# Reading images as 112 rows for the statistics, output stores on ScalarE's queue, and two joints in another order: one core, a four-stage kernel

## The chip, the core and the metric

The kernel runs on one core of a Trainium2 chip. Its engines are TensorE (PE, with its weight loads PEld), VectorE (DVE), ScalarE (ACT), GpSimd (POOL) and SyncE (SP), which here only issues DMAs. The metric is device time in microseconds (us) of one launch, as a median of runs.

## The reference

The input `x` is 32 images of 56 x 56 x 64 float32 (3136 tokens of 64 channels, 784 KB an image). Cut to what matters:

```
x = x + conv3x3( sign( BN( GN(x) ) ), sign(W) * mean|W| )      # GN, BN: over all images
t = tokens(x)                                                  # 3136 x 64
t = t + attn( LN(t) )                                          # here a constant per head
t = t + stu( LN(t) )     # u: first 2048 / f tokens; FFT of 4096 points with 16 filters
                         # irfft( rfft(phi) * rfft(u) ), mixed by M (64 x 64); plus 3 taps
```

The normalisation of the convolution's input needs statistics over every image before the first sign can be taken, so each image is read twice.

## The kernel before

The work runs in four stages, one after the other, each a program of its own on every engine, tied by semaphores.

**Preparation.** All 32 images are read once for their statistics. `load_x` (L454) loads one image into one of four slots of `xs` (the tile `shared`) as 98 rows of 32 tokens; `turn_x` (L658) turns it with 16 PE transposes, four to a PSUM bank, and `count` (L1035) takes `bn_stats` of each bank on DVE. Slots 0 to 3 of the last round hold images 0 to 3, which the next stage uses where they lie. Between images, PE also computes filter spectra (`filters_r`, L668) and mixes the matrices M (`mix_branches`, L679), whose results ACT and POOL split into bfloat16 parts. Every fourth image DVE copies four results (`keep_round`, L1030).

**Convolution and first transform.** A pipeline over images: sign, convolution, residual, layer norm, and a transform over the row index (`transform_a`, L751). `store_t2` (L493) writes the new tokens to `t2_dram`; `store_spec` (L498) writes the transform of two images at a time to `spec_dram`, which is laid out by frequency plane v (32 planes of 128 rows x 2048 columns, 64 columns an image).

**Frequency planes.** A loop over v = 0 to 31, two half steps each. SP loads a plane (`load_sa`, L545) into one of two slots of `sa`; PE transforms it (`transform_r`, L830), DVE copies it out with transposes (`copy_x`, L1174), PE multiplies (`products`, L857), makes the kernels of a later plane (`next_kernel`, L895) and transforms back (`inverse_f2`, L874); ACT copies to `zr` and `store_z` (L559) writes eight DMAs a plane to `inv_dram`.

**Last transform.** For 16 groups of two images: `load_group` (L612) loads a group of `inv_dram` (2 MB) into one of four slots of `zv`, and `load_t2` (L585) the tokens of later images into `res`; `inverse_v` (L938) transforms on PE, `add` (L1215) adds on DVE, `store_group` (L625) writes two images to the output. Images 8 to 11 are loaded in the stage before (`res_ahead`).

All these DMAs are issued by SP in the order of its program, each behind the wait in front of it. The joint from the second to the third stage (L514 to L536) loads the first 30 images of plane 0, stores the last two images' transforms plane 0 first, loads their columns of plane 0, stores the other 31 planes in eight DMAs, waits for all of it, and only then begins the loop, whose first load is plane 1. The joint to the last stage (L593 to L610) mixes the last `store_z` with eight `load_t2` and loads the first group in three pieces (planes 0 to 15, 16 to 30, 31) as these are stored:

```python
if k == 2:
    for slot in range(2):
        sp.wait_ge(zr_stored[slot], 128 * ((VLO - slot) // 2))
    load_first_group(0, VLO // 2)
    load_first_group(VLO // 2, VLO // 2 - 1)
```

## Time and profile before

| | |
|---|---|
| median of 3 runs (lowest to highest) | 1325.23 us (1324.75 to 1327.68) |
| the profiled execution: its own time, its span | 1316.39 us, 1314.6 us |
| PE, DVE, ACT, POOL busy, share of the span | 79%, 62%, 44%, 21% |
| DMA, mean rate over the span | 208 GB/s |
| granted TensorE clock, mean | 0.906 |

The span is the time from the first to the last instruction of the profiled execution. The granted clock is a share of TensorE's full speed (1.00 is 2.4 GHz, 0.50 is 1.2 GHz). The DMA share is the mean busy share of the core's 16 DMA engines. In rows of the timeline, SPq stands for a DMA issue on SP's queue, and the bracket at the end gives how long the engine was idle before the row and what ended that.

### The profile page before, as it was taken

To read this page: it belongs to the slowest core of one execution; us is meant where nothing else is said; L and a number is where in the kernel's file an instruction comes from. 1 tells how busy PE (TensorE), PEld (TensorE's weight loads), DVE (VectorE), ACT (ScalarE), POOL (GpSimd) and SP (SyncE) were. 2 spreads that over 40 slices of the span, in tenths; PEclk is the share of its full clock that TensorE was granted. 3 is DMA by queue.
4 is the path that set the end of the run, shared out by engine and by line. 5 is a ranking of instruction groups with operands and counts; after the bars stand their busy time and mean duration, and the time that the engine had idled before them with its cause. 6 is when DMAs were issued, how large, how long until landed. Compare 5 with 4: busy or idle time off the path is not lost.

```text
span 1314.6 us, 35441 instructions
## 1 busy us (share of the span) xinstructions
PE 1041.0 (79%) x14578; PEld 694.6 (53%) x14578; DVE 809.9 (62%) x1231; ACT 584.9 (44%) x906; POOL 273.0 (21%) x75
## 2 busy tenths in 40 slices
PE   1577689899999999855999999999999509755544
PEld 0554577677767777523566666666666203211111
DVE  4457878898989988643566666666666206433323
ACT  1036257777777777522555555555555300000000
POOL 1026125566566665610000000000000000000000
PEclk9797789999999999987999999999999759877667
DMA  9888634988888888665776767767675989999996
GB/s 212 210 214 199 198 98 121 240 206 228 219 219 234 221 218 222 156 125 165 187 185 157 170 169 170 180 159 172 164 174 129 249 147 376 347 320 325 310 296 247
DMA packets 176544, 274.07 MB, mean 208 GB/s; under 512 B 16808, under 2 KB 154424, under 8 KB 154744
## 3 DMA queue, kind: packets, MB, share of 16 engines
q1 hardware_dynamic: 175036, 269.81, 76.3%
q10 hardware_dynamic: 1394, 2.51, 0.6%
q8 instruction: 99, 1.62, 0.5%
q14 instruction: 15, 0.12, 0.0%
HBM read 152.07 MB, written 120.21 MB: 207 GB/s over the span
## 4 chain that ended last, share of the span: by engine, by line
PE 53%; DMA 29%; SPq 6%; ACT 5%; issue 4%; DVE 3%; ACTq 0%; DVEq 0%
PE psum L870 10%; PE psum L844 9%; PE psum L730 8%; DMA zv<-inv_r_store 8%; PE psum L788 7%; DMA shared<-in_x 7%; DMA t_store<-x 6%; PE psum L891 5%; PE psum L946 4%; PE psum L759 4%; PE psum L772 3%; DMA out_dram<-res_odd 3%; SPq L564 2%; ACT near L1318 2%; DMA out_dram<-res_ahead 2%
## 5 line engine op out<-in xcount | busy, mean ns | idle before, releaser
L946 PE MATMUL psum<-zv,idft_v_crop 128*98 128x512 f32 x256 | 140.2, 713 | 117.3 <-DMA zv<-inv_r_store 117.3
L1182 DVE STREAM_TRANSPOSE xd<-psum 128x512 f32<-128x512 f32 x256 | 160.8, 686 | 106.2 <-PE psum L844 106.2
L946 PEld LDWEIGHTS psum<-zv,idft_v_crop 128*98 128x98 f32 x256 | 50.0, 201 | 208.4 <-issue 163.1
L788 PE MATMUL psum<-bits,conv_same 128*128 128x196 bf16 x768 | 143.4, 254 | 10.3 <-ACT convc L1347 10.3
L844 PE MATMUL psum<-sa,dft_rv 64*32 64x512 f32 x2048 | 126.9, 602 | 24.3 <-DMA sa<-spec_a_store 24.3
L788 PE MATMUL psum<-near,conv_next 128*128 128x196 bf16 x768 | 143.1, 254 | 0.0
L759 PE MATMUL psum<-u,dft_a_crop 98*128 98x512 f32 x256 | 127.2, 623 | 18.2 <-ACT spec_a L1338 18.0
L1457 POOL TENSOR_TENSOR u<-x,mean 98x2048 f32<-98x2048 f32 x32 | 116.0, 3623 | 106.9 <-DVE mean L1156 106.9
L1447 POOL TENSOR_TENSOR u<-u,rstd 98x2048 f32<-98x2048 f32 x32 | 116.0, 3624 | 90.1 <-DVE rstd L1147 90.1
L730 PE MATMUL psum<-y_parts,x_parts 105*64 105x128 bf16 x4096 | 127.3, 220 | 1.0 <-issue 1.0
L1389 ACT COPY zr<-psum 128x512 f32<-128x512 f32 x128 | 68.8, 589 | 123.5 <-PE psum L891 113.1
L730 PEld LDWEIGHTS psum<-y_parts,x_parts 105*64 105x64 bf16 x4096 | 119.5, 110 | 6.0 <-issue 6.0
L1347 ACT ACTIVATE convc<-psum,conv_bias,conv_scale 128x392 f32<-128x392 f32 x128 | 86.3, 680 | 58.7 <-PE psum L788 58.7
L1379 ACT COPY pr<-psum 128x512 f32<-128x512 f32 x128 | 75.0, 586 | 58.5 <-PE psum L870 56.4
L1113 DVE TENSOR_SCALAR bits<-psum,bin_scale,bin_thr 128x392 bf16<-128x392 f32 x128 | 81.7, 680 | 29.3 <-PE psum L748 27.6
L665 PE MATMUL psum<-ident,shared 98*128 98x98 f32 x512 | 61.5, 285 | 48.0 <-DMA shared<-in_x 33.7
L1230 DVE TENSOR_TENSOR shared<-psum,shared 98x512 f32<-98x512 f32 x48 | 33.0, 691 | 104.9 <-PE psum L946 64.2
L1045 DVE BATCH_NORM_STATS2 stats<-psum 128x6 f32<-128x392 f32 x128 | 64.9, 548 | 39.9 <-PE psum L665 39.2
L1139 DVE TENSOR_TENSOR x<-psum,shared 98x512 f32<-98x512 f32 x128 | 80.9, 672 | 13.3 <-PE psum L772 12.0
L665 PEld LDWEIGHTS psum<-ident,shared 98*128 98x128 f32 x512 | 55.3, 165 | 61.5 <-issue 32.3
L1230 DVE TENSOR_TENSOR res_odd<-psum,res_odd 98x512 f32<-98x512 f32 x64 | 44.2, 692 | 67.9 <-DMA res_odd<-t_store 53.5
L1338 ACT COPY spec_a<-psum 128x512 f32<-128x512 f32 x128 | 72.2, 587 | 26.1 <-PE psum L759 25.3
(140 smaller groups left out, 1565.1 us busy)
## 6 DMA issues: line engine op xcount, KB each, us to landing
shared<-in_x SPq DMA_DIRECT2D x60, 784.0 KB
inv_r_store<-zr SPq DMA_DIRECT2D x256, 128.0 KB, 2.9
sa<-spec_a_store SPq DMA_DIRECT2D x31, 1024.0 KB, 6.1
spec_a_store<-spec_a SPq DMA_DIRECT2D x60, 512.0 KB, 9.2
zv<-inv_r_store SPq DMA_DIRECT2D x15, 2048.0 KB, 34.5
t_store<-x SPq DMA_DIRECT2D x32, 784.0 KB
res_odd<-t_store SPq DMA_DIRECT2D x16, 784.0 KB
out_dram<-res_odd SPq DMA_DIRECT2D x16, 784.0 KB
```

What stands on the lines that cost most here:

```text
L665: last = nc.tensor.transpose(psum[:, n, m * A:(m + 1) * A], xs[0:A, k, rp * P:(rp + 1) * P], ident[0:A, 0:A])
L730: last = nc.tensor.matmul(psum[g * C:(g + 1) * C, bank + q // 4, (q % 4) * P:(q % 4 + 1) * P].rearrange("p (s n) -> p s n", s=2), x_parts[ ...
L759: nc.tensor.matmul(psum[:, 6 + n % 2, :], dft_a_crop[0:A, n, :], u[0:A, (k - 5) % 4, n * BANKF:(n + 1) * BANKF], start=True, stop=True).th ...
L788: last = nc.tensor.matmul(psum[:, 2 + n % 2, g * TB // 2:(g + 1) * TB // 2].rearrange("p (q a) -> p q a", q=4), taps[:, ky, :], window(til ...
L844: last = nc.tensor.matmul(psum[q * R:(q + 1) * R, 2 * i + s, :].rearrange("p (b c) -> p b c", c=C // 2), dft_rv[s * C:(s + 1) * C, k % 2, ...
L870: last = nc.tensor.matmul(psum[s * C:(s + 1) * C, 6 + n % 2, m * C:(m + 1) * C], xd[:, k % 2, s, f2 // 2, :, f2 % 2], gk[k // 2][:, s, (k ...
L946: nc.tensor.matmul(psum[0:A, m % 8, :], idft_v_crop[:, n, :], zv[:, g, 8 * n:8 * n + 8, h, :], start=True, stop=True).then_inc(v_inverse, 1)
L1113: nc.vector.tensor_scalar(window(bits, k % 2, PW + 4 * n, 0, A), psum[:, n % 2, 0:TB].rearrange("p (q a) -> p q a", a=A), bin_scale[:, bas ...
L1182: last = nc.vector.transpose(xd[:, k % 2, s, :, i * B + 16 * h:i * B + 16 * h + 16, :].rearrange("p w b o -> p b w o"), psum[:, 2 * i + s, ...
L1347: nc.scalar.activation(out, psum[:, 2 + n % 2, 0:CHUNK].rearrange("p (q a) -> p q a", q=8), ACT.Identity, bias=conv_bias[:, n // 2:n // 2 ...
L1447: nc.gpsimd.tensor_tensor(part, part, per_token(rstd, k % 2), ALU.mult).then_inc(u_ready, 1)
L1457: nc.gpsimd.tensor_tensor(u[0:A, (k - 2) % 4, :].rearrange("p (r d) -> p r d", d=C), x1[0:A, k % 2, :].rearrange("p (r d) -> p r d", d=C), ...
```

## The change

- **Preparation.** 28 of the 32 image loads read the image as 112 rows of 28 tokens; the turn takes 14 transposes of 112 columns, spread 4, 4, 3, 3 over the four banks, and `bn_stats` reads 448 or 336 columns a bank. The last round (images 0 to 3) stays at 98 rows, and is taken out of the loops for that.
- **Joint to the planes.** The last two images' transforms are stored for planes 0 and 1 first; then SP issues the first 30 images of plane 1, then the last columns of planes 0 and 1, then the other stores in three parts (planes 2 and 3; 4 to 15; 16 to 31). It waits for planes 2 and 3 alone before the loop, and for the rest ahead of the loads of images 8 to 11. PE's transform of plane 1 and DVE's copies of it go behind plane 0's products and kernels.
- **Joint to the last transform.** Two `load_t2` instead of four go between the last `store_z`, none behind the second plane, two behind all `store_z`; then one wait for every plane, and the first group is loaded whole. The other four `load_t2` go behind the loads of groups 1 and 2. `zr` becomes two tiles so that the slot of group 3 covers other tiles than before.
- **Stores.** `store_group` moves from SP to ACT, which has nothing else in the last stage.

```diff
+EVEN = 112
+EVEN_BLOCKS = (4, 4, 3, 3)
...
-                sp.dma_start(xs[0:A, k, :], one(x_rows, 4 * j + k).rearrange("o a n -> (o a) n")).then_inc(xin_loaded[k], 16)
+                if isinstance(j, int) and j == 0:
+                    sp.dma_start(xs[0:A, k, :], one(x_rows, 4 * j + k).rearrange("o a n -> (o a) n")).then_inc(xin_loaded[k], 16)
+                else:
+                    sp.dma_start(xs[0:EVEN, k, 0:T * C // EVEN], one(x_even_rows, 4 * j + k).rearrange("o a n -> (o a) n")).then_inc(xin_loaded[k], 16)
...
-            for first, n, stored in ((0, 1, spec_first), (1, VLO // 2 - 1, spec_stored[1]), (VLO // 2, VLO // 2, spec_stored[1])):
+            def store_last_spec(first, n, stored):
                 for q in range(4):
                     sp.dma_start(spec_dram[first:first + n, spec_rows(q), (B - 2) * C:B * C],
                                  spec_a[q * VLO + first:q * VLO + first + n, 1, :, :, :].rearrange("p r b d -> p r (b d)")).then_inc(stored, 16)
-                if first == 0:
-                    sp.wait_ge(spec_first, 64)
-                    sp.dma_start(sa[:, 0, (B - 2) * C:B * C], spec_dram[0, :, (B - 2) * C:B * C]).then_inc(sa_last, 16)
+
+            store_last_spec(0, 2, spec_first)
             for k in range(2):
                 sp.wait_ge(t2_stored[k], 16 * B // 2)
-                sp.wait_ge(spec_stored[k], 64 * (B // 4 + k))
+            load_dft_rv(0, 1)
+            sp.dma_start(sa[:, 1, 0:(B - 2) * C], spec_dram[1, :, 0:(B - 2) * C]).then_inc(sa_loaded[1], 16)
+            sp.wait_ge(spec_first, 64)
+            for k in range(2):
+                sp.dma_start(sa[:, k, (B - 2) * C:B * C], spec_dram[k, :, (B - 2) * C:B * C]).then_inc(sa_last[k], 16)
+            store_last_spec(2, 2, spec_second)
+            store_last_spec(4, VLO // 2 - 4, spec_stored[1])
+            store_last_spec(VLO // 2, VLO // 2, spec_stored[1])
+            sp.wait_ge(spec_second, 64)
...
+                    sp.wait_ge(spec_stored[1], 64 * (B // 4 + 1))
                     for ahead in range(4):
...
-                if k < 2:
-                    sp.wait_ge(prod_done, 4 * (VLO - 2 + 2 * k))
-                    for image in range(4 * k, 4 * k + 4):
+                if k == 0:
+                    sp.wait_ge(prod_done, 4 * (VLO - 2))
+                    for image in range(2):
                         load_t2(0, image)
-                if k == 2:
-                    for slot in range(2):
-                        sp.wait_ge(zr_stored[slot], 128 * ((VLO - slot) // 2))
-                    load_first_group(0, VLO // 2)
-                    load_first_group(VLO // 2, VLO // 2 - 1)
-            sp.wait_ge(zr_stored[1], 128 * VLO // 2)
-            load_first_group(VLO - 1, 1)
+            for image in range(2, 4):
+                load_t2(0, image)
+            for slot in range(2):
+                sp.wait_ge(zr_stored[slot], 128 * VLO // 2)
...
+                if isinstance(j, int) and j == 0 and g >= 1:
+                    if g == 1:
+                        sp.wait_ge(prod_done, 4 * VLO)
+                    for image in range(4 if g == 1 else 2 * g + 2, 2 * g + 4 if g < 3 else 8):
+                        load_t2(0, image)
...
-                    store_group(j - 1 if g < 2 else j, (g - 2) % 4)
...
-                    for m in range(4):
-                        rp = 4 * n + m
-                        last = nc.tensor.transpose(psum[:, n, m * A:(m + 1) * A], xs[0:A, k, rp * P:(rp + 1) * P], ident[0:A, 0:A])
+                        for m in range(EVEN_BLOCKS[n]):
+                            rp = sum(EVEN_BLOCKS[:n]) + m
+                            last = nc.tensor.transpose(psum[:, n, m * EVEN:(m + 1) * EVEN], xs[0:EVEN, k, rp * P:(rp + 1) * P], ident[0:EVEN, 0:EVEN])
...
                 for h in range(2):
-                    if live(j, k, -1):
+                    if live(j, k, -1) and 4 * j + k > 0:
                         transform_r(*((j, k + 1) if k < 3 else (j + 1, 0)), h)
...
                         next_kernel(j, k, h, 1)
+                    if 4 * j + k == 0:
+                        transform_r(0, 1, h)
...
+                    if at_first:
+                        copy_x(0, 1, h)
...
+            def store_group(j, g):
+                for h in range(2):
+                    k = 2 * g + h
+                    act.wait_ge(summed, 32 * j + 4 * k + 4)
+                    act.dma_start(one(out_rows, 8 * j + k).rearrange("o a n -> (o a) n"), res(j, k)).then_inc(out_stored[k], 16)
```

## Rows read from the trace of the kernel before

**Rows 1.** Waits of PE: total us, times, the longest in us.

```profile
PE psum L946 <- DMA zv<-inv_r_store: 117.3, 13, 39.9
...
PE psum L665 <- DMA shared<-in_x: 33.7, 18, 13.2
...
PE psum L844 <- DMA sa<-spec_a_store: 24.3, 2, 22.2
```

**Rows 2.** Timeline of PE in the preparation: start, us, what, [idle before].

```profile
86.39 1.56 PE L665 MATMUL psum<-ident,shared 98*128 98x98 f32 x16 [0.24 <-DMA shared<-in_x]
...
90.37 1.57 PE L665 MATMUL psum<-ident,shared 98*128 98x98 f32 x16 [0.52 <-DMA shared<-in_x]
```

**Rows 3.** Windows: stretch, length, busy us of five engines, clock, DMA share, GB/s.

```profile
72.00:88.00 16.00, 12.22 (x153) 9.41 (x152) 9.50 (x24) 6.60 (x9) 2.14 (x1) 1.00 0.90 215
...
132.00:143.00 11.00, 7.78 (x66) 7.15 (x64) 11.00 (x22) 5.63 (x1) 5.34 (x1) 0.84 0.89 278
...
1088.00:1096.00 8.00, 8.00 (x17) 2.87 (x17) 5.53 (x8) 0.00 (x0) 0.00 (x0) 0.85 1.01 434
```

**Rows 4.** Timeline of DVE, the copy of the fifth round in the preparation.

```profile
116.48 9.04 DVE L1033 COPY moments<-round_moments 128x8 f32 x1
```

**Rows 5.** Timeline of POOL, the instruction that was running then.

```profile
114.58 10.92 POOL L1429 TENSOR_TENSOR mix<-mix,x_parts 105x4096 f32<-105x4096 f32 x1 [4.14 <-ACT x_parts L1283]
```

**Rows 6.** Timeline of PE at the joint to the planes.

```profile
579.79 1.95 PE L844 MATMUL psum<-sa,dft_rv 64*32 64x512 f32 x32 [2.08 <-DMA sa<-spec_a_store]
...
604.99 3.67 PE L844 MATMUL psum<-sa,dft_rv 64*32 64x512 f32 x32 [22.24 <-DMA sa<-spec_a_store]
...
618.42 1.95 PE L844 MATMUL psum<-sa,dft_rv 64*32 64x512 f32 x32
```

**Rows 7.** Timeline of SP's queue at that joint: issue start, us spent issuing.

```profile
572.66 3.33 SPq L528 DMA_DIRECT2D spec_a_store<-spec_a  x4
577.61 0.33 SPq L532 DMA_DIRECT2D sa<-spec_a_store  x1
577.98 15.35 SPq L528 DMA_DIRECT2D spec_a_store<-spec_a  x8
...
599.70 0.43 SPq L549 DMA_DIRECT2D sa<-spec_a_store  x1
```

**Rows 8.** Window while those last stores run.

```profile
584.00:596.00 12.00, 0.00 (x0) 0.00 (x0) 0.00 (x0) 0.00 (x0) 0.00 (x0) 0.55 0.76 111
```

**Rows 9.** Timeline of PE at the joint to the last transform.

```profile
1040.00 1.99 PE L891 MATMUL psum<-prt,idft 64*64 64x512 f32 x8 [8.68 <-DMA idft<-table_idft_f]
...
1085.95 14.47 PE L946 MATMUL psum<-zv,idft_v_crop 128*98 128x512 f32 x28 [39.86 <-DMA zv<-inv_r_store]
```

**Rows 10.** Timeline of SP's queue at that joint.

```profile
1026.27 13.31 SPq L564 DMA_DIRECT2D inv_r_store<-zr  x8
1039.63 1.93 SPq L578 DMA_DIRECT2D res_odd<-t_store  x4
...
1058.31 3.52 SPq L574 DMA_DIRECT2D zv<-inv_r_store  x8
1061.88 15.72 SPq L564 DMA_DIRECT2D inv_r_store<-zr  x8
```

**Rows 11.** Windows: one of that joint, three of the last transform.

```profile
1060.00:1080.00 20.00, 0.00 (x0) 0.00 (x0) 0.00 (x0) 0.00 (x0) 0.00 (x0) 0.50 0.98 131
...
1100.00:1116.00 16.00, 15.87 (x37) 5.78 (x35) 12.89 (x20) 0.00 (x0) 0.00 (x0) 1.00 0.95 347
...
1208.00:1254.00 46.00, 29.35 (x48) 10.22 (x48) 16.60 (x24) 0.00 (x0) 0.00 (x0) 0.72 0.94 319
1254.00:1300.00 46.00, 25.09 (x40) 8.90 (x41) 12.85 (x19) 0.00 (x0) 0.00 (x0) 0.67 0.88 294
```

**Rows 12.** Waits of SP's queue: for output stores to land, and for sums.

```profile
SPq L578 <- DMA out_dram<-res_odd: 61.6, 12, 13.3
SPq L629 <- DVE res_odd L1230: 40.4, 9, 13.3
```

More of the change, by code:

```diff
@@ L581, in step @@
                 for part, behind in ((load_sa, 0), (load_idft, 2)):
-                    if live(j, k, behind) and not (part is load_sa and isinstance(j, int) and 4 * j + k == 0):
+                    if live(j, k, behind) and not (part is load_sa and isinstance(j, int) and 4 * j + k < 2):
                         part(j, k)
@@ L623, in load_group @@
                         load_t2(j, k)
-            def store_group(j, g):
-                for h in range(2):
-                    k = 2 * g + h
-                    sp.wait_ge(summed, 32 * j + 4 * k + 4)
-                    sp.dma_start(one(out_rows, 8 * j + k).rearrange("o a n -> (o a) n"), res(j, k)).then_inc(out_stored[k], 16)
-            for g in range(4):
-                load_group(0, g)
-            for g in range(2):
-                store_group(0, g)
-            for g in range(4):
-                load_group(1, g)
-                store_group(0 if g < 2 else 1, (g - 2) % 4)
+            for j in range(2):
+                for g in range(4):
+                    load_group(j, g)
             with sp.Fori(2, B // 8) as j:
@@ L640, in _ @@
                     load_group(j, g)
-                    store_group(j - 1 if g < 2 else j, (g - 2) % 4)
-            for g in range(2, 4):
-                store_group(B // 8 - 1, g)
             for k in range(8):
@@ L662, in turn_x @@
                     due(pe, x_counted, 16 * i + 4 * k + n - 3)
-                    for m in range(4):
-                        rp = 4 * n + m
-                        last = nc.tensor.transpose(psum[:, n, m * A:(m + 1) * A], xs[0:A, k, rp * P:(rp + 1) * P], ident[0:A, 0:A])
+                    if isinstance(i, int) and i == B // 4 - 1:
+                        for m in range(4):
+                            rp = 4 * n + m
+                            last = nc.tensor.transpose(psum[:, n, m * A:(m + 1) * A], xs[0:A, k, rp * P:(rp + 1) * P], ident[0:A, 0:A])
+                    else:
+                        for m in range(EVEN_BLOCKS[n]):
+                            rp = sum(EVEN_BLOCKS[:n]) + m
+                            last = nc.tensor.transpose(psum[:, n, m * EVEN:(m + 1) * EVEN], xs[0:EVEN, k, rp * P:(rp + 1) * P], ident[0:EVEN, 0:EVEN])
                     last.then_inc(x_transposed, 1)
@@ L698, in _ @@
                 mix_branches(n)
-            with pe.Fori(5, B // 4) as i:
+            with pe.Fori(5, B // 4 - 1) as i:
                 for k in range(4):
                     turn_x(i, k)
+            for k in range(4):
+                turn_x(B // 4 - 1, k)
             pe.wait_ge(mix_copied, 2 * C // 8)
@@ L836, in transform_r @@
                 due(pe, xd_ready, 4 * v + 2 * h)
-                if h == 1 and isinstance(j, int) and v == 0:
-                    pe.wait_ge(sa_last, 16)
+                if h == 1 and isinstance(j, int) and v < 2:
+                    pe.wait_ge(sa_last[v], 16)
                 for i in range(2):
@@ L1052, in _ @@
             count(0, True)
-            with dve.Fori(1, B // 4) as i:
+            with dve.Fori(1, B // 4 - 1) as i:
                 count(i, False)
+            count(B // 4 - 1, False)
             dve.wait_ge(x_counted, 4 * B)
@@ L1196, in step @@
             def step(j, k):
+                at_first = isinstance(j, int) and 4 * j + k == 0
                 for h in range(2):
-                    if live(j, k, -1):
+                    if live(j, k, -1) and not at_first:
                         copy_x(*((j, k + 1) if k < 3 else (j + 1, 0)), h)
@@ L1412, in _ @@
             rounds(act, step, 1, 1, B // 4 - 1)
+            def store_group(j, g):
[3 more added lines that the diff above has]
+                    act.dma_start(one(out_rows, 8 * j + k).rearrange("o a n -> (o a) n"), res(j, k)).then_inc(out_stored[k], 16)
+            for j in range(2):
+                for g in range(4):
+                    store_group(j, g)
+            with act.Fori(2, B // 8) as j:
+                for g in range(4):
+                    store_group(j, g)
         @block.gpsimd
```

28 lines of the change are left out of this document (12 added, 16 removed).

## Prediction

> **What bounds the kernel now.** I read the waits of PE first, then for each place that they name the timelines of PE and of SP's queue and the windows around it. The two long compute stages keep PE nearly full, and the change doesn't touch them; PE's large waits lie elsewhere: 117.3 us for groups of the last transform, the longest 39.9; 33.7 us for images in the preparation; 24.3 us for planes, nearly all in one wait of 22.2 [rows 1]. So what counts is the preparation, two joints and the last stage, each limited by DMA.
>
> In the preparation the reader sees a pace: images 13 and 14 are turned 3.98 us apart, and PE is idle 0.52 us of that, so PE alone would need 3.46 [rows 2]. DMA shows a share of 0.90 at 215 GB/s, against 1.01 and 434 GB/s where loads of 128 rows run [rows 3]. A share of 0.875 is 14 of 16 engines, and 98 rows are 14 times 7. In the same shape, though, the rate was 278 GB/s at 0.89 over 132 to 143 us [rows 3]: 14 engines don't always move the same.
>
> In the joint to the planes PE stands still from about 582.7 to 604.99 us [rows 6]. SP meanwhile issues stores for 15.35 us, and plane 1's load only at 599.70 [rows 7]. The stores run at 111 GB/s [rows 8].
>
> In the joint to the last transform PE stands still for 39.86 us up to 1085.95 [rows 9]. Two things are late in SP's order: the second block of four token loads goes out at 1039.63, after 13.31 us of issuing behind the first, and the last plane's stores, issued at 1061.88, lie behind the eight pieces of the first group [rows 10]. These pieces, 15 or 16 rows each, run at 131 GB/s with a share of 0.98 [rows 11]; 128-row loads of the same data run at 434 [rows 3]. From there on DMA is full at 319 GB/s [rows 11].
>
> **Part 1, 112 rows.** With 16 engines instead of 14, an image takes 7/8 of its time if each engine keeps its pace. 3.98 becomes 3.48, which PE's 3.46 just allows: 0.50 us for each of the eight images with mixing. Elsewhere 803 KB at 215 GB/s is 3.73 us, so 0.47. Up to image 19 that is about 20 x 0.48 = 9.6 us. After it the gain stops. DVE's copy of the fifth round takes 9.04 us [rows 4], until POOL's instruction ends at 125.5 [rows 5]; that instruction starts when the mixing ends, so both move forward together, and DVE's 11 images behind them set the end; about 1 us more can come from the last load. Bounds: nothing, if a common limit sets 215 GB/s (the 278 says that the limit isn't the number of engines alone); 18 us, if the 12 images outside the mixing reach 7/8 of 803 KB at 278, 2.5 us (12 x 1.2 plus 8 x 0.5). I take 8, near the plain 7/8. Turn and statistics cost nothing: 14 x 112 columns are the 16 x 98, and PE's 0.50 us idle per image hides an uneven bank; without that cover it would be some 0.1 us an image. The unrolled last round adds no work.
>
> The Trainium skill (DMA: Bandwidth & Descriptors, "Why a DMA increments its semaphore by 16 and not by 1") says that the number of engines is the largest divisor up to 16 of the row counts on both sides: 14 for 98, 16 for 112. The share of 0.90 agrees [rows 3]. By it alone, without the PE limit, part 1 would be 10 us. The same rule speaks against the next part: a store of two planes would run on two engines.
>
> **Part 2, joint to the planes.** Plane 1's transform needs 30 images that are long stored, and two more columns. These loads now go out at about 577, into a DMA that is nearly idle there. The first stores carry two planes instead of one: four of them are issued in 3.33 us from 572.66, and SP goes on 1.6 us later [rows 7]. 131 KB more cost between 0.6 us (111 GB/s) and 9.4 (two engines at a sixteenth of it each); I take 2, since the wait is mostly latency. The second half of plane 0 then starts at about 582.5 instead of 579.79, plane 0's products at 586, and plane 1's transforms run among them until about 598: four blocks of work that were behind the stall.
>
> The stall moves to plane 2. Its load is issued behind the remaining stores, 1.97 MB at 111 GB/s = 17.7 us [rows 8], which start at about 580.5 behind plane 1's 1 MB (2.6 us): 601, plus 2 to 5 us for the small stores, plus 4 us for the load: 607 to 610. I take 608.5. Before, plane 2's transform began at 618.42 [rows 6]; the first transform after a stall takes 3.67 us at the low clock instead of 1.95, so 9.9 - 1.7 = 8, and I take 7.5. Bounds: 3 with the 9.4 us, 11 with no loss. The new wait for all stores stands ahead of the loads of images 8 to 11; behind it in the queue is plane 4, for which PE asks only about 12 us later, so it costs nothing; were the stores 12 us later than 606, each us would show.
>
> **Part 3, joint to the last transform.** With two token loads instead of four behind plane 28's stores, plane 31's table no longer waits until 1040.00 [rows 9]: I put it at 1030, 1.6 MB of tokens ending there instead of 3.2, which is when PE asks. A plane's stores are 1 MB, 5 us at a rate like the 215 GB/s [rows 3]: plane 29's end at about 1035; ACT's last copies wait for them and for PE's last two blocks (2 us each at the low clock [rows 9]) and end at about 1040; plane 31's stores land at 1046.5. Then two token loads (1.6 MB, 5.5 us, already issued) and the first group whole, 2.1 MB at 434 GB/s = 4.9 us plus latency: PE starts at about 1057, 29 us earlier. Not all of that is kept: at 1085.95 all eight token loads had landed, now four haven't; 3.2 MB at 319 GB/s are 10 us. That leaves 19; I take 18.5. Bounds: 12 (the last store lands at 1053) and 24.
>
> **Part 4, stores on ACT.** SP no longer waits for sums (40.4 us in one row) and its loads pass the stores; its waits for landed stores (61.6) [rows 12] should shrink. None of it is worth anything by itself while DMA is full: 76.4 MB are left to move from 1057 on, 239 us at 319 GB/s. I take 0, with what two mixed queues do to the rate as bounds: 294 GB/s [rows 11] makes 260 us, 20 worse; 347 [rows 11] makes 220, 19 better. The Trainium skill (the same page, "Issuing engines are not separate DMA queues") says that several issuing engines save only issue time. The full share agrees [rows 11], and the sum has 0 for it.
>
> **Sum.** 8 + 7.5 + 18.5 + 0 = 34 us. All stages follow one another on the path, so it is kept to the end. The profiled execution took 1316.4 us itself, which makes 1282; the median of the runs lies 8.8 above it, and 1325.2 - 34 = 1291.
>
> **Rivals.**
> - The images are not limited by engines: part 1 gives 0 to 2, and the time is 1298. For it: 278 GB/s at the same share [rows 3]. Against: the share at 14/16 throughout.
> - Plane 2 is as late as plane 1 was: the two-plane stores hold two engines, part 2 gives nothing, 1299. For it: stores from few partitions are slow already [rows 8]. Against: 10 us of room.
> - The last stage gains rate, 347 GB/s, as loads are no longer stuck behind stores: 1272. Against: before, the queue was full too.
> - The last stage loses rate as reads and writes mix in two queues, 294 GB/s: 1311.
> - Slower than before: the same mechanism, deeper. Stores that go out at once take turns with the loads, groups arrive late, and the rate falls below 76.4 MB / (239 + 34) = 280 GB/s. From there on it is slower; at 270 GB/s 1335. For it: nothing in the last stage but the 294 at its end, where little is left to load.
>
> **Chances.** Forecast 0.50, first rival 0.18, second 0.08, third 0.10, fourth 0.09, slower 0.03, and 0.02 that several bounds meet at about no change. The likeliest gives 1291. Bounds of parts 1 to 3 around it span 1272 to 1310; with the rivals 1273 to 1308 leaves out two in ten. A time within 0.2% is about what a measurement of this kernel can't tell from no change. Faster by more: 0.95; within: 0.02; slower: 0.03.
>
> **What would show it.** Right: a DMA share near 1.0 and 235 GB/s or more over the preparation's middle, and POOL's instruction of 10.92 us starting near 106 instead of 114.58 us; PE's wait for planes at plane 2, ending some 10 us before it now begins plane 2; no window near 131 GB/s in the last joint, PE's wait there near 20 us; a last stage of about 239 us behind PE's start. Wrong: an unchanged 215 GB/s at a share of 1.0 (rival one); a long landing of the first stores (rival two); a last stage over 250 us (the fourth), or over 273 (slower).

## The result, and the profile after

| | before | after |
|---|---|---|
| median (lowest to highest), 4 runs each, same chip | 1324.99 us (1321.01 to 1327.68) | 1260.15 us (1255.51 to 1264.21) |
| profiled execution: own time, span | 1316.39, 1314.6 us | 1262.59, 1260.8 us |
| first matmul of the convolution | 167.43 | 157.47 |
| last block of products in the planes | 1028.16 | 1016.31 |
| first matmul of the last transform | 1085.95 | 1048.06 |
| from there to the end of the span | 228.7 us | 212.7 us |

The ratio is 0.9512, with a 95% interval of 0.9467 to 0.9557: faster by 65 us, where 34 were forecast, and 13 us below the range's lower end (1273). Of the 53.8 us between the two spans, 10.0 come in the preparation, 1.9 up to the end of the planes, 26.0 in the joint to the last transform, and 15.9 in the last stage, which the sum had 10 us longer. (The ratios leave out the slower executions of a kernel, and of the runs below the profiled executions of three, the joint to the planes alone, tokens ahead of the groups, and 104 rows, were such slower ones, so their last stages read long.)

PE's waits in the changed kernel, as in [rows 1]: each of the three has shrunk, most in the first.

```profile
PE psum L956 <- DMA zv<-inv_r_store: 89.9, 12, 21.1
...
PE psum L670 <- DMA shared<-in_x: 17.5, 9, 8.1
...
PE psum L851 <- DMA sa<-spec_a_store: 12.3, 2, 6.7
```

The preparation, PE's timeline: the images are now 3.38 us apart, with no idle bracket ([rows 2] had 3.98, 0.52 of it idle).

```profile
77.39 1.56 PE L670 MATMUL psum<-ident,shared 112*128 112x112 f32 x14
...
80.77 1.56 PE L670 MATMUL psum<-ident,shared 112*128 112x112 f32 x14
```

The first two windows of [rows 3], after. From 72 to 88 us, where only images are loaded, the share is now full; per share the pace is what it was, 241 / 1.02 = 236 against 215 / 0.90 = 239. So two more engines work at the same pace. (The other window, the first row here, is no longer the same work: it now holds the end of the round of 98 rows and a store of 1680 KB.)

```profile
132.00:143.00 11.00, 7.98 (x60) 7.29 (x58) 8.74 (x23) 0.37 (x1) 0.00 (x0) 0.75 0.79 270
72.00:88.00 16.00, 15.30 (x105) 8.67 (x103) 9.97 (x26) 7.71 (x10) 7.97 (x1) 1.00 1.02 241
```

The stall of [rows 4, 5] is still there, 12 to 13 us earlier: DVE's copy takes 9.51 us, and ends when POOL's instruction does, at 113.2.

```profile
102.33 10.88 POOL L1457 TENSOR_TENSOR mix<-mix,x_parts 105x4096 f32<-105x4096 f32 x1 [2.08 <-ACT x_parts L1297]
```

```profile
103.74 9.51 DVE L1043 COPY moments<-round_moments 128x8 f32 x1
```

The joint to the planes, PE ([rows 6]). Plane 0's second half starts after a wait of 5.55 us, plane 1's blocks at 582.72 and 589.39, and the stall is now plane 2's, with 6.73 us instead of 22.24. The two last rows are stalls for which the profile shows no releaser.

```profile
572.13 3.67 PE L851 MATMUL psum<-sa,dft_rv 64*32 64x512 f32 x32 [5.55 <-DMA sa<-spec_a_store]
...
582.72 1.95 PE L851 MATMUL psum<-sa,dft_rv 64*32 64x512 f32 x32
...
599.39 3.67 PE L851 MATMUL psum<-sa,dft_rv 64*32 64x512 f32 x32 [6.73 <-DMA sa<-spec_a_store]
...
613.87 0.82 PE L877 MATMUL psum<-shared,xd 128*64 128x64 f32 x20 [1.69 <-issue]
...
622.28 3.50 PE L877 MATMUL psum<-gk_odd,xd 128*64 128x64 f32 x62 [2.64 <-issue]
```

SP's queue there ([rows 7]): the last columns go out 6.8 us behind the first stores (4.95 before), and plane 2's load behind 20.02 us of stores.

```profile
561.53 3.35 SPq L537 DMA_DIRECT2D spec_a_store<-spec_a  x4
...
568.33 0.81 SPq L548 DMA_DIRECT2D sa<-spec_a_store  x2
569.18 20.02 SPq L537 DMA_DIRECT2D spec_a_store<-spec_a  x12
...
592.52 1.44 SPq L565 DMA_DIRECT2D sa<-spec_a_store  x1
```

The joint to the last transform, PE ([rows 9]) and SP's queue ([rows 10]): the last stores of a plane are issued at 1028.10 instead of 1061.88, the first group as a whole at 1035.17, and PE waits 21.09 us instead of 39.86.

```profile
1024.99 1.99 PE L898 MATMUL psum<-prt,idft 64*64 64x512 f32 x8 [2.94 <-ACT zr_odd L1403]
1048.06 8.31 PE L956 MATMUL psum<-zv,idft_v_crop 128*98 128x512 f32 x14 [21.09 <-DMA zv<-inv_r_store]
```

```profile
1028.10 4.58 SPq L580 DMA_DIRECT2D inv_r_store<-zr_odd  x8
1032.71 1.45 SPq L587 DMA_DIRECT2D shared<-t_store  x2
1035.17 0.83 SPq L622 DMA_DIRECT2D zv<-inv_r_store  x2
```

The last stage in windows ([rows 11] had 347 falling to 319 and 294). These are the rows that the prediction had not foreseen: DMA was full before and is full now, and yet it moves 354 to 391 GB/s.

```profile
1060.00:1100.00 40.00, 27.16 (x55) 9.90 (x54) 18.51 (x27) 0.00 (x0) 0.00 (x0) 0.87 0.95 390
1100.00:1140.00 40.00, 23.92 (x52) 8.64 (x50) 17.53 (x27) 0.00 (x0) 0.00 (x0) 0.88 0.96 391
1140.00:1180.00 40.00, 27.84 (x48) 9.87 (x48) 12.75 (x21) 0.00 (x0) 0.00 (x0) 0.77 0.95 360
1180.00:1220.00 40.00, 23.58 (x38) 8.24 (x38) 12.17 (x20) 0.00 (x0) 0.00 (x0) 0.74 0.92 354
```

SP no longer waits for sums at all ([rows 12]); its waits for landed stores did not shrink.

```profile
SPq L587 <- DMA out_dram<-res_odd: 69.3, 12, 12.0
```

### The profile page after: what moved, and what is told of

It reads as the page before. It is cut to its first block, busy times and chain, and to the rows that moved or that the text cites. A ratio compares the mean times of both kernels' runs of the same rounds, so it can differ in the third digit from the quotient of the medians.

```text
span 1260.8 us, 35301 instructions
## 1 busy us (share of the span) xinstructions
PE 1042.7 (83%) x14522; PEld 694.2 (55%) x14522; DVE 805.7 (64%) x1231; ACT 584.1 (46%) x906; POOL 272.9 (22%) x75
## 4 chain that ended last, share of the span: by engine, by line
PE 51%; DMA 31%; issue 5%; ACT 5%; SPq 5%; DVE 3%; ACTq 0%; DVEq 0%
PE psum L877 10%; PE psum L851 9%; DMA res_odd<-t_store 9%; PE psum L737 8%; DMA t_store<-x 8%; PE psum L795 7%; DMA shared<-in_x 6%; PE psum L898 5%; PE psum L766 4%; DMA zv<-inv_r_store 4%; DMA out_dram<-res_odd 3%; PE psum L779 3%; PE psum L670 2%; ACT near L1332 2%; SPq L537 2%
## 5 line engine op out<-in xcount | busy, mean ns | idle before, releaser
L795 PE MATMUL psum<-bits,conv_same 128*128 128x196 bf16 x768 | 139.9, 250 | 9.0 <-ACT convc L1361 8.8
L766 PE MATMUL psum<-u,dft_a_crop 98*128 98x512 f32 x256 | 130.8, 638 | 18.5 <-ACT spec_a L1352 18.5
L851 PE MATMUL psum<-sa,dft_rv 64*32 64x512 f32 x2048 | 130.4, 610 | 12.6 <-DMA sa<-spec_a_store 12.3
L795 PE MATMUL psum<-near,conv_next 128*128 128x196 bf16 x768 | 139.6, 250 | 0.0
L1244 DVE TENSOR_TENSOR res_odd<-psum,res_odd 98x512 f32<-98x512 f32 x64 | 41.1, 685 | 74.9 <-DMA res_odd<-t_store 54.8
L670 PE MATMUL psum<-ident,shared 112*128 112x112 f32 x392 | 52.3, 296 | 37.6 <-DVE stats L1055 20.1
L1055 DVE BATCH_NORM_STATS2 stats<-psum 128x6 f32<-128x448 f32 (+2 forms) x128 | 64.8, 547 | 28.8 <-PE psum L670 26.5
L877 PEld LDWEIGHTS psum<-shared,xd 128*64 128x64 f32 x2048 | 65.7, 140 | 30.3 <-issue 17.2
L877 PEld LDWEIGHTS psum<-gk_odd,xd 128*64 128x64 f32 x2048 | 65.9, 141 | 28.8 <-issue 15.8
L795 PEld LDWEIGHTS psum<-bits,conv_same 128*128 128x128 bf16 x768 | 74.6, 97 | 11.6 <-ACT convc L1361 11.1
```

Of the source, the lines that this page charges most:

```text
L766: nc.tensor.matmul(psum[:, 6 + n % 2, :], dft_a_crop[0:A, n, :], u[0:A, (k - 5) % 4, n * BANKF:(n + 1) * BANKF], start=True, stop=True).th ...
L795: last = nc.tensor.matmul(psum[:, 2 + n % 2, g * TB // 2:(g + 1) * TB // 2].rearrange("p (q a) -> p q a", q=4), taps[:, ky, :], window(til ...
L851: last = nc.tensor.matmul(psum[q * R:(q + 1) * R, 2 * i + s, :].rearrange("p (b c) -> p b c", c=C // 2), dft_rv[s * C:(s + 1) * C, k % 2, ...
L877: last = nc.tensor.matmul(psum[s * C:(s + 1) * C, 6 + n % 2, m * C:(m + 1) * C], xd[:, k % 2, s, f2 // 2, :, f2 % 2], gk[k // 2][:, s, (k ...
```

## The experiments

Each ran in four executions or more, beside the kernel before on the same chip; the runs are not all from one chip, so a difference of two ratios is a better measure than one of two medians. "Last stage" is the time from the last transform's first matmul to the end of the span, in the profiled execution. Executions of one kernel lie up to 2.6% apart (the kernel before: 1305.6 to 1339.8 beside the 112 rows), and the last stage is part of it: with the same code and order it took 228.7 us in the kernel before and 244.2 in the run with the 112 rows alone.

| kernel | median | ratio to before (95%) | last stage |
|---|---|---|---|
| after | 1260.2 | 0.951 (0.947 to 0.956) | 212.7 |
| before + stores on ACT | 1315.8 | 0.990 (0.978 to 1.001) | 222.8 |
| after, stores on SP | 1302.7 | 0.977 (0.968 to 0.986) | 264.9 |
| after, SP waits for the sums | 1259.3 | 0.946 (0.938 to 0.953) | 221.1 |
| before + 112 rows | 1313.5 | 1.000 (0.982 to 1.019) | 244.2 |
| before + joint to the planes | 1327.3 | 0.995 (0.988 to 1.002) | 243.6 |
| before + joint to the last transform | 1314.5 | 0.997 (0.976 to 1.018) | 248.3 |
| the same + stores on ACT | 1273.9 | 0.967 (0.945 to 0.988) | 222.4 |
| after, tokens ahead of the groups | 1276.7 | 0.970 (0.953 to 0.987) | 233.2 |
| after, every second image in 30 to 127 | 1257.2 | 0.948 (0.941 to 0.955) | 221.9 |
| the same, stores on SP | 1296.4 | 0.979 (0.972 to 0.987) | 256.5 |
| after, stores on SP, tokens on ACT | 1277.0 | 0.964 (0.957 to 0.970) | 230.5 |
| after, stores on SP, tokens 128 x 1568 | 1237.1 | 0.933 (0.926 to 0.939) | 201.5 |
| after, tokens 128 x 1568 | 1225.9 | 0.924 (0.919 to 0.930) | 195.2 |
| after, tokens 96 + 2 rows | 1277.0 | 0.964 (0.956 to 0.972) | 236.5 |
| after, tokens 64 + 32 + 2 rows | 1287.6 | 0.974 (0.966 to 0.983) | 241.2 |
| after, tokens 104 rows | 1289.5 | 0.970 (0.961 to 0.980) | 252.5 |
| after, tokens 128 full rows | 1244.2 | 0.945 (0.939 to 0.950) | 205.6 |
| before, tokens 128 full rows | 1278.9 | 0.968 (0.960 to 0.977) | 204.9 |

The theories at the start were two. The stores on ACT raise the last stage's rate, because two queues run side by side; or the order does, because SP no longer stands at the sums. The rival to both was that the reordered joint made the gain and the stores nothing.

**The stores on ACT alone, and everything without them.**

```diff
 # SP's last stage
-                    store_group(j - 1 if g < 2 else j, (g - 2) % 4)
 # ACT's program, behind its planes
+            with act.Fori(2, B // 8) as j:
+                for g in range(4):
+                    store_group(j, g)
```

> The kernel before with one part of the change alone: the stores of the last stage on ACT's queue, the loads left on SP in their order. If that part is what moved the last stage (a rate of 320 GB/s becoming 359, on 73.2 MB left at PE's start), the stage takes 204 us instead of 228.7 and the time is about 25 us below the kernel before, near 1300. If it is worth nothing, as the prediction had it, the time is that of the kernel before within 3 us, and the higher rate came from the reordered joint. A half each would be some 12 us.

Measured: 11 us less, with an interval that reaches no change. For the same edit taken back in the changed kernel:

> The changed kernel with the stores of the last stage back on SP, each behind the loads of two groups later as before; all other parts kept. If the stores on ACT are the 26 us that the prediction missed, the last stage takes some 239 us (76.4 MB at 320 GB/s) and the time is 1284 to 1288, near the 1291 predicted. If they are worth nothing, the time stays within 3 us of the changed kernel.

Measured: 42 us more (1302.7 against 1260.2). So by the medians the stores on ACT are worth some 11 us in one surrounding and 42 in the other (by the ratios 14 and 34), and the other three parts alone come to a ratio of 0.977, 0.968 to 0.986: the 34 us forecast for them (0.974) lie in that interval. The windows of this kernel show the low rate at a full share.

```profile
1100.00:1140.00 40.00, 26.33 (x47) 9.24 (x47) 16.02 (x24) 0.00 (x0) 0.00 (x0) 0.74 0.96 316
1140.00:1180.00 40.00, 20.77 (x35) 6.93 (x33) 12.41 (x19) 0.00 (x0) 0.00 (x0) 0.70 0.93 306
1180.00:1220.00 40.00, 19.20 (x32) 6.67 (x32) 11.07 (x16) 0.00 (x0) 0.00 (x0) 0.73 0.93 292
```

**The queue or the order.** SP waits where it waited when it issued the stores itself.

```diff
+            def wait_sums(j, g):
+                for h in range(2):
+                    sp.wait_ge(summed, 32 * j + 8 * g + 4 * h + 4)
                 for g in range(4):
                     load_group(j, g)
+                    wait_sums(j - 1 if g < 2 else j, (g - 2) % 4)
```

> The changed kernel, stores on ACT, but SP waits for the same sums at the same places in its order as when it issued the stores itself. So the loads are held back as before, and only the queue of the stores differs. Theory of the order (loads gain because SP no longer stands at the sums, 66 us of waits before): the last stage goes back to about 239 us, and the time to about 1286. Theory of the second queue (reads and writes go at once, whatever the order): the time stays within 4 us of the changed kernel, and the rate between 1080 and 1140 us at 380 GB/s or more.

Measured: 1259.3, no different from the changed kernel. SP's waits for the sums are back, 62.1 us in the first row, and the rate stays. The theory of SP's waits falls, and that of the second queue is left for now.

```profile
SPq L394 <- DVE res_odd L1253: 62.1, 5, 14.7
...
SPq L394 <- DVE shared L1253: 40.1, 3, 15.5
```

```profile
1100.00:1140.00 40.00, 22.50 (x42) 8.04 (x41) 11.79 (x19) 0.00 (x0) 0.00 (x0) 0.75 0.96 384
1140.00:1180.00 40.00, 23.70 (x43) 8.13 (x41) 14.90 (x24) 0.00 (x0) 0.00 (x0) 0.79 0.94 351
```

**The other parts one by one.** The 112 rows alone (the load, the turn and the statistics of the diff above):

```diff
-                sp.dma_start(xs[0:A, k, :], one(x_rows, 4 * j + k).rearrange("o a n -> (o a) n")).then_inc(xin_loaded[k], 16)
+                    sp.dma_start(xs[0:EVEN, k, 0:T * C // EVEN], one(x_even_rows, 4 * j + k).rearrange("o a n -> (o a) n")).then_inc(xin_loaded[k], 16)
```

> The kernel before with the 112 rows alone. The prediction's 8 us, with its bounds of 0 and 18; the changed kernel's first convolution matmul came 10.0 us earlier than before. So about 10 us below the kernel before, and a last stage that stays near 229 to 240 us. A rival: the gain is passed on only in part, as the later stages wait for DMA anyway, 0 to 5 us.

The first convolution matmul came at 158.3 instead of 167.4. The last stage took 244.2 us in this execution, so the time itself says nothing. The joint to the planes alone:

```diff
+            store_last_spec(0, 2, spec_first)
...
+            load_dft_rv(0, 1)
+            sp.dma_start(sa[:, 1, 0:(B - 2) * C], spec_dram[1, :, 0:(B - 2) * C]).then_inc(sa_loaded[1], 16)
```

> The kernel before with the reordered joint to the planes alone. As predicted, plane 2's transform starts some 7.5 us earlier for good, and the time is about 1317. If what the joint gains is given back within the planes, as the trace of the changed kernel suggests (the later transforms are ahead by 7, 4, 4 us, the last products by 2), the time is 1320 to 1325.

By the time inconclusive (0.988 to 1.002); its size is read from the profiles of all runs, below. The joint to the last transform alone, and with the stores on ACT:

```diff
-                    for image in range(4 * k, 4 * k + 4):
+                    for image in range(2):
                         load_t2(0, image)
...
-            load_first_group(VLO - 1, 1)
```

> The kernel before with the reordered joint to the last transform alone, stores on SP. By the prediction's part 3 the last transform starts 29 us earlier, the last stage is 10 us longer (239), and the time falls by 18.5 us, to about 1307. By what the changed kernel with its stores on SP showed (a last stage of 264.9 us), the stage is 36 us longer, and the time rises by some 7 us instead of falling.

> The kernel before with the joint to the last transform and the stores on ACT together, neither the 112 rows nor the joint to the planes. Theory that these two parts need each other: the last stage is 213 to 221 us as in the changed kernel, and the time 52 to 55 us below the kernel before, near 1273. Theory that each is worth what it shows alone (stores 11 us, and the joint 0 to 18): 1297 to 1315.

The first gave 0.997 (0.976 to 1.018), which can't tell 18 us from nothing; its last transform starts at 1051.6, and the stage then takes 248.3 us. With the stores on ACT the median falls by 41 us more, to 1273.9, as the theory of parts that need each other expected. Whether the place of the token loads matters was asked directly:

```diff
             for image in range(2, 4):
                 load_t2(0, image)
+            sp.wait_ge(prod_done, 4 * VLO)
+            for image in range(4, 8):
+                load_t2(0, image)
```

> The changed kernel with the token loads of images 4 to 7 put back ahead of the first group, as before, all else kept. If only the bytes count, the last transform starts some 8 to 10 us later, the last stage is as much shorter, and the time stays within 3 us of the changed kernel. If the place of these loads (mixed in with the groups, where the stores of the other queue run) is what made the last stage fast, the last stage loses rate as in the kernel before with stores on ACT (328 GB/s against 359), and the time is 10 to 20 us longer.

Measured: 16 us more than the changed kernel (25 by the ratios, whose intervals just overlap). In the profiled execution the rate falls from 375 to 293 within the stage, with the stores on ACT. Its last stage reads long, but a run further down, with the token loads cut, falls from 405 to 306 in the same way.

```profile
1110.00:1150.00 40.00, 12.62 (x23) 4.39 (x22) 9.94 (x16) 0.00 (x0) 0.00 (x0) 0.68 0.96 375
1150.00:1190.00 40.00, 18.95 (x32) 6.45 (x30) 9.98 (x16) 0.00 (x0) 0.00 (x0) 0.67 0.96 293
```

So a second queue doesn't set the rate by itself: at the same share and the same two queues it is 375 in one stretch and 293 in the next. I took this to mean that something in what is moved makes the engines slow. The suspects were the partitions, the direction, and the token loads of 98 rows.

**The partitions.** The Trainium skill (SBUF — State Buffer, "Door 1: The DMA port swizzle") says that a transfer's rate depends on how many of 16 ports its partitions reach. By its table 98 rows from partition 0 put eight rows on the even ports and four on most odd ones. Alternating images between the lower and the upper partitions evens that out over two images.

```diff
+            rows = slice(0, A) if k % 2 == 0 else slice(P - A, P)
-            return shared[0:A, k, :] if k < 4 else res_odd[0:A, k - 4, :]
+            return shared[rows, k, :] if k < 4 else res_odd[rows, k - 4, :]
```

> The changed kernel, but every second image of the last stage lies in partitions 30 to 127 instead of 0 to 97: its tokens are loaded there, the last transform writes there (30 zero columns ahead of its weights), and it is stored from there; 112 us of other work are untouched. Theory that the loads of 98 rows are slow because they crowd the same partitions: a group of two images spreads its token loads and stores over all partitions, a group takes 12.6 us or a little more instead of 15.1, the last stage 180 to 195 us, and the time is about 1235. Theory that only the number of queues matters: the last stage stays at 213 to 222 us, and the time within 5 us of the changed kernel.

> The same move of every second image to partitions 30 to 127, in the changed kernel with its stores back on SP (last stage 264.9 us, 1303). If crowded partitions are what makes the single queue slow, the last stage falls to some 220 us and the time to about 1260 without a second queue. If reads and writes in one queue are the cause, it stays at 245 to 265 us and the time at 1285 to 1303.

Measured: 1257.2 and 1296.4, each within the intervals of its partner (1260.2, 1302.7). The theory of unevenly loaded ports falls in both. Whether several engines meet at one port at the same moment is not tested by this edit.

**The direction.** Token loads on ACT's queue in place of the stores.

```diff
 # SP: stores as in the kernel before; token loads from image 12 on move from load_group to ACT:
+                    act.wait_ge(out_stored[k], 16 * j)
+                    act.dma_start(res(j, k), one(t2_dram, 8 * j + k).rearrange("o a n -> (o a) n")).then_inc(res_loaded[k], 16)
```

> The changed kernel with the stores back on SP and the token loads from image 12 on moved to ACT's queue in their place. Theory that any second queue helps, because an engine then takes turns between two kinds of transfers: the last stage is 213 to 225 us and the time 1255 to 1270. Theory that it must be the stores that have a queue of their own (they no longer lie behind loads, so buffers come free earlier): the last stage stays at 245 to 265 us and the time at 1285 or more.

Measured: 1277.0, between the two: 26 of the 42 us. Loads and stores need not be apart; taking the token loads out of the queue of the groups does most of it.

**The rows of the token loads.** The same bytes in 128 rows, with the stores on SP and then on ACT (these two kernels add tokens to the wrong places of the output, so they show times only):

```diff
-                sp.dma_start(res(j, k), t2_rows(8 * j + k)).then_inc(res_loaded[k], 16)
+                sp.dma_start(whole(j, k)[0:P, 0:A * ROW // P], t2_even(8 * j + k)).then_inc(res_loaded[k], 16)
```

> The changed kernel with its stores on SP, and each token load from image 0 on read as 128 rows of 1568 elements instead of 98 rows of 2048: the same bytes from the same place, on 16 engines, spread over all partitions. The tokens are then added to the wrong places of the output; stores and sums are as they were. If the loads of 98 rows are what holds the single queue back, the last stage falls from 264.9 us to 215 to 235. If the mix of reads and writes in one queue does, it stays at 245 to 265.

> The changed kernel, stores on ACT, with the token loads as 128 rows of 1568 elements, as in the run with stores on SP that took 1237 us (so again the tokens are added to the wrong places). If the stores' own queue gained only by relieving the 98-row token loads, it gains nothing here: 1230 to 1242. If it has a gain of its own (reads and writes side by side), the time falls by tens of us again, below 1215; the engines at 424 GB/s would allow a last stage of 180 us, 1216.

Measured: 1237.1 with one queue, 65 us below the same kernel with 98 rows, and 1225.9 with two. One queue now runs at 400 GB/s and a share of 1.00, where it ran at 306 to 316:

```profile
1100.00:1140.00 40.00, 27.50 (x46) 9.53 (x45) 15.30 (x23) 0.00 (x0) 0.00 (x0) 0.74 0.99 400
1140.00:1180.00 40.00, 28.00 (x47) 9.78 (x46) 15.91 (x24) 0.00 (x0) 0.00 (x0) 0.74 1.00 403
```

With these loads mended the stores on ACT are worth some 11 us (the two intervals of the ratio still overlap), not 42: the second queue had mostly been relieving the loads of 98 rows.

**What about the 98 rows.** The Trainium skill (DMA: Bandwidth & Descriptors, "Why a DMA increments its semaphore by 16 and not by 1") says that the number of engines is the largest divisor up to 16 of the row counts on both sides. By that rule 98 rows go to 14 engines, 96, 64 and 32 to 16, and 104 to 13; the shares of 0.90 with 98 rows and 1.02 with 112 agree. The loads were cut, and lengthened:

```diff
+                for lo, hi in TOKEN_CUTS:      # ((0, 96), (96, 98)), or ((0, 64), (64, 96), (96, 98))
+                    sp.dma_start(res(j, k)[lo:hi], t2_rows(8 * j + k)[lo:hi]).then_inc(res_loaded[k], 16)
```

> The changed kernel with each token load of the last stage but the four ahead cut in two: rows 0 to 95 (16 engines, 6 rows each) and rows 96 and 97. Theory that an engine's share must be 16 engines at equal work: the rate rises to about 400 GB/s as with the 128-row loads, the last stage takes some 190 to 200 us, and the time is 1235 to 1245. Theory that the eight rows to an engine are what matters (and six are as bad as seven): within 6 us of the changed kernel.

> The changed kernel with each token load of the last stage but the four ahead cut in three: 64 rows (16 engines, 4 rows each), 32 rows (16 engines, 2 each) and 2 rows, so that no engine's rows straddle a block of eight partitions. Theory that straddling makes engines get in each other's way: the rate rises to about 400 GB/s, and the time is 1235 to 1245. Theory that the spread over all 128 partitions is what counts: within 6 us of the changed kernel, or above it by the issue of two more loads an image (some 1 us an image on SP, hidden while DMA is full).

Both made it slower, by 17 and 27 us. With 96 + 2 rows all 16 engines are at work at a share near 1, and from 1140 us on the rate is below the changed kernel's 360 and 354 (ahead of that it was 405 and 389):

```profile
1140.00:1180.00 40.00, 21.83 (x38) 7.38 (x36) 11.37 (x19) 0.00 (x0) 0.00 (x0) 0.74 0.99 306
1180.00:1220.00 40.00, 18.72 (x32) 6.61 (x32) 12.03 (x20) 0.00 (x0) 0.00 (x0) 0.78 0.98 307
```

```diff
+            def t2_rows(image):
+                return t2_all[bass.ds(image * A, TOKEN_ROWS), :]      # 128, or 104
-                sp.dma_start(res(j, k), t2_rows(8 * j + k)).then_inc(res_loaded[k], 16)
+                sp.dma_start(whole(j, k), t2_rows(8 * j + k)).then_inc(res_loaded[k], 16)      # TOKEN_ROWS partitions of the tile
```

> The changed kernel with token loads of 128 rows of 2048 elements: the 98 rows of the image and the 30 that follow, which go to partitions that nothing reads (one store of 30 rows is added early, behind the last image). All results are kept. 30 rows more for some 26 images are 6.4 MB more, 82.8 MB instead of 76.4. If eight rows to each of 16 engines bring the rate to 400 GB/s and more as with the loads of 1568 elements, the last stage takes 200 to 207 us instead of 212.7, and the time is 1248 to 1256. If the higher rate came from the shorter rows, the rate stays at 359 GB/s and the time is about 1278.

> The changed kernel with token loads of 104 rows: the image's 98 and the 6 that follow, on 13 engines with eight rows each. All results are kept, 77.7 MB instead of 76.4. If eight rows to an engine are enough, the packets run near their shortest time, a group takes some 14.2 us on these 13 engines, and the time is about 1250. If all 16 engines and all partitions have to take part alike, the rate stays at 340 to 360 GB/s or falls, and the time is 1262 to 1285.

128 full rows move 30% more for each load, and the median is 1244.2 (1241.6 to 1246.3), below every run of the changed kernel; by the ratio it is 9 us, and the two intervals overlap a little. 104 rows, eight to an engine, made it slower, by some 25 us going by the ratios. The rate with 128 full rows:

```profile
1060.00:1100.00 40.00, 29.99 (x65) 11.26 (x64) 20.95 (x32) 0.00 (x0) 0.00 (x0) 0.87 0.99 415
1100.00:1140.00 40.00, 20.72 (x37) 6.98 (x35) 12.83 (x21) 0.00 (x0) 0.00 (x0) 0.79 1.01 424
1140.00:1180.00 40.00, 26.34 (x48) 9.27 (x48) 14.79 (x24) 0.00 (x0) 0.00 (x0) 0.83 0.99 415
```

Last, the same edit in the kernel before, without anything of the change:

> The kernel before, none of the change in it, with the token loads of the last stage taking 128 rows of 2048 elements (the image's 98 and 30 more that nothing reads); stores still on SP. If these loads alone made the last stage slow there too, its rate rises from 320 to about 400 GB/s for some 6 to 8 MB more (about 80 MB from the last transform's start), the stage takes about 205 us instead of 229 to 244, and the time falls by 25 to 35 us to about 1295. If the kernel before was held by its order of loads and stores instead, the rate stays near 320 GB/s, and the time rises by the bytes, some 20 us.

Measured: 1278.9, 46 us less (42 by the ratio), with stores on SP and SP's old order. The windows hold 392 to 399 GB/s from 1090 to 1250 us, where the kernel before fell from 374 to between 315 and 323, and to 299 behind that. The last row is the kernel before, for the same stretch as the row above it:

```profile
1090.00:1130.00 40.00, 30.95 (x67) 10.97 (x65) 23.24 (x35) 0.00 (x0) 0.00 (x0) 0.96 1.00 392
1130.00:1170.00 40.00, 23.71 (x42) 8.64 (x43) 13.51 (x20) 0.00 (x0) 0.00 (x0) 0.79 0.99 399
1170.00:1210.00 40.00, 22.88 (x42) 7.83 (x41) 14.16 (x21) 0.00 (x0) 0.00 (x0) 0.81 0.98 394
...
1170.00:1210.00 40.00, 20.61 (x35) 7.44 (x36) 11.07 (x16) 0.00 (x0) 0.00 (x0) 0.74 0.95 315
```

What stays open is why. The fast runs have in common that every load of the stage, groups and tokens, is cut into the same 128 rows. With loads of 98, 96 + 2, 64 + 32 + 2 or 104 rows in between, whichever partitions they go to, the rate falls in the course of the stage, and they cost most in one queue with the rest.

The packets in the traces (the pieces of a row that an engine moves one by one, here of 8 or 16 KB) show how a full share and a low rate go together. In the run with 128 full rows and stores on ACT (1060 to 1180 us) the stores' 8 KB packets, still from 98 rows, take 309 ns and the groups' 16 KB packets 615, on average. In the changed kernel with stores on SP (1100 to 1220 us) 8 KB packets take 404 and the groups' 806; one in twenty takes 641 or 1208 and more, twice the time of an undisturbed one. So the low rate is packets that last longer, those of the 128-row group loads too, and an engine counts as busy all the while. What holds them up was not seen, as the trace doesn't say which engine moved a packet. Two idle engines, and an uneven load of the ports over two images, are ruled out as the main cause; engines that meet at one port at the same moment stay an untested rival.

## Why the prediction was wrong, point by point

The step that failed is part 4, "None of it is worth anything by itself while DMA is full ... I take 0". The runs show 42 us in its place (34 by the ratios), by the same edit taken back in the changed kernel; the term was put at nothing. The working behind it took the full queue's 319 GB/s as the limit of the stage, so that bytes alone set its length. But a full share was no proof of a limit: one queue runs at 306 GB/s with a share of 0.93, or at 403 with a share of 1.00, by the shape of one of its loads. The Trainium skill, which I followed there (DMA: Bandwidth & Descriptors, "Issuing engines are not separate DMA queues"), says that several issuing engines save only issue time. The measurement differs with loads of 98 rows: 42 us, none of which is SP's wait for the sums; with loads of 128 rows some 11 us remain. The hint was in [rows 3] and [rows 11]: 434 GB/s for loads of 128 rows alone and 319 where loads of 98 rows and stores mix in, both near a full share. I read the first for the group's load and never asked it of the stage.

- **Part 1, 112 rows (8).** Right. The first convolution matmul came 10.0 us earlier in the profiled pair; over seventeen profiles (all but the three that read long) it lies at 159.0 to 169.1 without the 112 rows (five, mean 164.9) and at 155.8 to 160.6 with them (twelve, mean 158.2), 6.7 us. Engines keep their pace, as the plain rule had it, and the first rival (no limit by engines) falls.
- **Part 2, joint to the planes (7.5).** The mechanism is right: plane 2's transform starts at 599.39, 19.0 us earlier, of which 10.0 come from the preparation and 1.7 are the clock. Not all of it is kept. From plane 0's first transform to the last products the stage takes 454.9 to 457.2 us without this part (five profiles with 98-row loads, mean 456.1) and 447.8 to 455.7 with it (eight, mean 451.6): 4.5 us, within the bounds of 3 to 11. Some of the rest goes in the stalls without a releaser shown above (1.69 and 2.64 us; before 1.12 and 0.73 at these places). In the three runs with 128-row loads ahead the stage takes 446.5 to 447.2, and in the kernel before with 128 full rows 452.5, against 456.1; so the four loads of images 8 to 11 may have a share in it, which was not followed further. One figure of the working is off: two planes hold 131 KB together, which is 65.5 KB more than one, not 131. The term of 2 us was right all the same, 6.80 against 4.95.
- **Part 3, joint to the last transform (29 earlier, 10 given back).** From the end of the last products to the last transform's start, 54.5 to 56.5 us became 28.7 to 30.5 where the token loads have 98 rows: 26 us for the 29. More than 10 seems to be given back: with the stores on SP the stage took 248.3, 256.5 and 264.9 us against 228.7 and 244.2, by the means 20 us more. This is rough, as the last two, which share their code for this stage, lie 15 us apart.
- **Part 4.** Above. The last stage took 212.7 to 222.4 us with stores on ACT in the new order, not 239.
- **The sum and the rivals.** The 34 us lie in the interval of the three parts without the fourth (19 to 42 us). Some of that is luck, as the profiles give smaller terms (6.7 us, 4.5 us, and 26 us less the 20 given back), and none of the three parts alone changed the time by more than the noise. The third rival, a gain in rate for the last stage, is what happened, and even its 347 GB/s and 1272 us were too little. Its reason, loads no longer stuck behind stores, is only half of it: SP's order is not it, the queue that the 98-row loads share is. The bounds of part 4 came from two windows of the same mixed queue, so neither could show what a queue without such loads does; and of the spread of the kernel before, 8.8 us between the profiled execution and the median, a part may lie in that stage too.

## What to carry to other kernels

A DMA share near 1 says that engines are busy, not that they move what they can: divide the rate by the share, compare it with the fastest window of the same trace, and look for the transfer whose shape differs before calling the queue a limit. Where one load in a stream has rows that don't fill all 128 partitions like the others, try it at full 128 rows, even with bytes that nobody reads (30% more bytes in these loads made the kernel before 46 us faster). And test two parts of a change together as well as one by one: 11 and 42 us were the same edit.

## What the runs showed of the hardware that I had not expected

- One queue of mixed loads and stores (in the changed kernel with its stores on SP, 1100 us on) ran at 292 to 316 GB/s with token loads of 98 rows and at 400 to 403 with the same bytes in 128 rows, at shares of 0.93 to 1.00.
- With two queues, cutting the 98 rows into 96 and 2 raised the share to 0.98 and 0.99 and the rate fell to 306; 128 rows with 30 useless ones reached 415 to 424.
- Loads of 112 rows alone run on a full share at 241 GB/s, hardly more than half of the 434 that loads of 128 rows reach [rows 3].
- An 8 KB packet of the stores took 309 ns in the changed kernel with token loads of 128 full rows; 8 KB packets took 404 on average in the changed kernel with its stores on SP, and 545 where images are loaded as 98 rows alone (72 to 88 us of the kernel before).
- The same code with the same data in the last stage took 228.7 and 244.2 us.
